# Graph network on one core: the relation stage in order of relations, with destination rows scattered to that order by the gated unit

### What does this kernel compute?

```python
edge_index = jnp.stack([src, dst])
h = jnp.maximum(_layernorm(x), 0.0);  x = x + L0(h, edge_index)             # two Chebyshev convolutions
h = jnp.maximum(_layernorm(x), 0.0);  x = x + L1(h, src, dst)               # gated unit, layer norm
h = jnp.maximum(_layernorm(x), 0.0);  x = x + L2(h, src, dst, edge_type_4)  # relations, below
h = jnp.maximum(_layernorm(x), 0.0);  x = x + L3(h, edge_index)             # neighbour sum, projections

def L2(feat, src, dst, etypes, W_rel, film_rel, h_bias, loop_w):     # 4 relations
    hW = jnp.einsum('nd,rdo->rno', feat, W_rel)
    hF = jnp.einsum('nd,rdo->rno', feat, film_rel)
    m, fw = hW[etypes, src], hF[etypes, dst]
    gamma, beta = fw[:, :128], fw[:, 128:]
    m = jax.nn.relu(gamma * m + beta)
    h = jax.ops.segment_sum(m, dst, num_segments=N)
    return h + h_bias + feat @ loop_w
```

### What does the change do?

A new stage `Order`, woven into the first phase, counts the edges of each relation on the chip and gives each edge a place in an order by relations, every relation padded to whole tiles (104 tiles in place of 100). It scatters one small record for each edge (the row to fetch, the row where its message goes) to a table in memory, with 100 indirect DMAs (`put`), which stand in GpSimd's order after the gathers of d0a's sixth block. The gated unit first fills a table `rows_in_order` with zeros (26 stores) and then scatters its destination rows to it, with four indirect DMAs to a destination block. `Film` runs over 26 blocks in the new order: one gather in place of two for the source rows, a plain load for the destination rows, no masks, one product for each tile with weights at an offset that TensorE reads into a register, and messages scattered to order of destinations. The destinations' own update moves from `Film` to d2, which now normalizes and transposes its rows, and s3 gathers its rows once in place of a load and a gather. The shares of the weave in phase c and a buffer depth in phase a (`D2`) change too.

```diff
--- before.py
+++ after.py
-    DX, DY, DH, D2, G = 13, 5, 2, 4, 2
+    DX, DY, DH, D2, G = 13, 5, 2, 2, 2
...
+class Order(Stage):
...
+    def room_free(self, eng):
+        eng.wait_ge(self.link, 12)
+        eng.wait_ge(self.sided, 1)
...
+        def put(b):
+            pool.wait_ge(self.cleared, 16)
+            pool.wait_ge(self.link, 12)
+            for i in range(c.tiles):
+                nc.gpsimd.indirect_dma_start(
+                    out=c.order_table, out_offset=bass.IndirectOffsetOnAxis(ap=self.at[:, i:i + 1], axis=0),
+                    in_=self.record[:, i], in_offset=None, bounds_check=c.order_table.shape[0] - 1,
+                    oob_is_err=False).then_inc(self.placed, 16)
+
+        return [(13, put)]
...
+        def records(b):
+            link = c.at_src[:, :, 1].bitcast(I32)
+            nc.vector.scalar_tensor_tensor(self.parts[:, 0:T], link, float(HALO - c.first_node_row), c.src_row[:, :], ALU.add, ALU.subtract)
+            nc.vector.scalar_tensor_tensor(self.parts[:, T:2 * T], link, float(c.order_tiles * P), self.place[:, :], ALU.add, ALU.subtract)
+            nc.vector.tensor_scalar(self.record[:, :, 1], c.slot_of[:, :], HALO, None, ALU.add).then_inc(self.between, 1)
+            dve.wait_ge(self.between, 8)
+            for k in range(2):
+                part = self.parts[:, k * T:(k + 1) * T]
+                last = nc.vector.scalar_tensor_tensor(part, link, float(c.wide), part, ALU.is_lt, ALU.mult)
+            last.then_inc(self.between, 1)
+            dve.wait_ge(self.between, 9)
+            nc.vector.scalar_tensor_tensor(self.record[:, :, 0], self.parts[:, 0:T], float(c.first_node_row), c.src_row[:, :], ALU.add, ALU.add)
+            nc.vector.tensor_tensor(c.third_at[:, :], self.parts[:, T:2 * T], self.place[:, :], ALU.add).then_inc(self.link, 1)
...
+        def wipe(i):
+            if i == 0:
+                sp.wait_ge(self.wiped, 1)
+                for b in range(self.c.order_tiles // TPB):
+                    sp.dma_start(slot_rows(self.c.rows_in_order, b, P), self.y[:, self.YD - 1]).then_inc(self.emptied, 16)
...
-        return [(9, power)]
+        def spread_out(i, half):
+            b = self.d(i)
+            if b is not None:
+                if b == 0 and half == 0:
+                    pool.wait_ge(self.emptied, 16 * (self.c.order_tiles // TPB))
+                pool.wait_ge(self.s["y"], i + 1)
+                for t in (2 * half, 2 * half + 1):
+                    k = b * TPB + t
+                    self.nc.gpsimd.indirect_dma_start(
+                        out=self.c.rows_in_order, out_offset=bass.IndirectOffsetOnAxis(ap=self.c.side_at[0:SIDE, k:k + 1], axis=0),
+                        in_=self.y[0:SIDE, i % self.YD, t], in_offset=None, bounds_check=self.c.rows_in_order.shape[0] - 1,
+                        oob_is_err=False).then_inc(self.spread_out.of(b), 16)
...
+        return [(9, power), (13, lambda i: spread_out(i, 0)), (14, lambda i: spread_out(i, 1))]
...
                 self.stored.wait(dve, i - self.YD)
+                if self.d(i - self.YD) is not None:
+                    self.spread_out.wait(dve, self.d(i - self.YD))
+            if i == self.YD - 1:
+                dve.wait_ge(self.emptied, 16 * (c.order_tiles // TPB))
             nc.vector.tensor_tensor(self.y[0:n, i % self.YD], self.zn[0:n, i % self.GD], self.x[0:n, i % self.XD], ALU.add).then_inc(s["y"], 1)
...
@@ -1859,117 +2085,80 @@
 
...
-        return [(2, load), (6, load_rel), (12, lambda b: store(0, self.s_out, b)), (13, lambda b: store(1, self.d_out, b)), (14, store_msg)]
+                sp.wait_ge(self.norm_ready[1], b - self.DR + 1)
+            sp.dma_start(self.x(1, b), slot_rows(self.c.rows_in_order, b, P)).then_inc(self.brought[1].of(b), 16)
+
+        def store(b):
+            sp.wait_ge(self.y_ready, b + 1)
+            sp.dma_start(slot_rows(self.s_out, b, P), self.y[:, b % self.DY]).then_inc(self.stored.of(b), 16)
+
+        return [(1, load), (12, store)]
...
-                i = b * TPB + t
                 nc.gpsimd.indirect_dma_start(
-                    out=self.xs[:, b % self.DX, t], out_offset=None, in_=self.table,
-                    in_offset=bass.IndirectOffsetOnAxis(ap=c.src_row[:, i:i + 1], axis=0),
...
+                    in_offset=bass.IndirectOffsetOnAxis(ap=c.order[:, b * TPB + t, 0:1], axis=0),
...
+
+        def send(b):
+            pool.wait_ge(self.msg_ready, b + 1)
             for t in range(TPB):
-                i = b * TPB + t
                 nc.gpsimd.indirect_dma_start(
-                    out=self.xs[:, b % self.DX, t], out_offset=None, in_=self.mend,
...
-                    bounds_check=self.mend.shape[0] - 1, oob_is_err=False).then_inc(self.mended.of(b), 16)
-
-        return [(2, mend), (0, bring)]
...
-        def mask(k, b):
-            dve.wait_ge(self.hT_ready[k], b + 1)
-            if k == 0:
-                self.rel_loaded.wait(dve, b)
-            if b >= 1:
-                dve.wait_ge(self.multiplied[k], b)
-            for q in range(NREL):
-                last = nc.vector.scalar_tensor_tensor(self.hm[k][:, q], self.rel[:, b % self.DR], float(q), self.hT[k][:, b % self.DH],
-                                                      ALU.is_equal, ALU.mult)
-            last.then_inc(self.masked[k], 1)
...
@@ -2030,40 +2220,40 @@
                 last = nc.tensor.transpose(self.p_t[:, t * P:(t + 1) * P], self.hn[k][:, b % self.DN, t], c.ident[:, :])
             last.then_inc(self.turned[k], 1)
 
-        def update(k, b):
-            pe.wait_ge(self.hT_ready[k], b + 1)
-            if k == 1:
-                pe.wait_ge(self.y_ready[0], b + 1)
-            elif b >= 1:
-                pe.wait_ge(self.y_ready[1], b)
+        def update(b):
...
             for t in range(TPB):
-                last = nc.tensor.matmul(self.p_u[:, t * P:(t + 1) * P], self.hT[k][:, b % self.DH, t * P:(t + 1) * P],
+                last = nc.tensor.matmul(self.p_u[:, t * P:(t + 1) * P], self.hT[0][:, b % self.DH, t * P:(t + 1) * P],
                                         c.weights["loop_w"][:, :], start=False, stop=t == TPB - 1)
-            last.then_inc(self.updated[k], 1)
...
+
+        def weights_at(b, t):
+
+            i = b * TPB + t
+            return pe.value_load(c.relation_at[0:1, i:i + 1], min_val=0, max_val=(NREL - 1) * P)
 
         def relate(b):
-            pe.wait_ge(self.masked[0], b + 1)
+            pe.wait_ge(self.hT_ready[0], b + 1)
             if b >= 1:
                 pe.wait_ge(self.ms_ready, b)
             for t in range(TPB):
-                for q in range(NREL):
-                    last = nc.tensor.matmul(self.p_m[:, t * P:(t + 1) * P], self.hm[0][:, q, t * P:(t + 1) * P],
-                                            c.weights["w_rel"][:, q * P:(q + 1) * P], start=q == 0, stop=q == NREL - 1)
+                last = nc.tensor.matmul(self.p_m[:, t * P:(t + 1) * P], self.hT[0][:, b % self.DH, t * P:(t + 1) * P],
+                                        c.weights["w_rel"][:, bass.ds(weights_at(b, t), P)], start=True, stop=True)
             last.then_inc(self.multiplied[0], 1)
 
         def films(b):
-            pe.wait_ge(self.masked[1], b + 1)
+            pe.wait_ge(self.hT_ready[1], b + 1)
             if b >= 1:
                 pe.wait_ge(self.gb_ready, b)
             for t in range(TPB):
-                for q in range(NREL):
-                    last = nc.tensor.matmul(self.p_f[:, t * 2 * P:(t + 1) * 2 * P], self.hm[1][:, q, t * P:(t + 1) * P],
-                                            c.weights["w_film"][:, q * 2 * P:(q + 1) * 2 * P], start=q == 0, stop=q == NREL - 1)
+                last = nc.tensor.matmul(self.p_f[:, t * 2 * P:(t + 1) * 2 * P], self.hT[1][:, b % self.DH, t * P:(t + 1) * P],
+                                        c.weights["w_film"][:, bass.ds(weights_at(b, t) * 2, 2 * P)], start=True, stop=True)
             last.then_inc(self.multiplied[1], 1)
 
-        return [(10, relate), (10, lambda b: update(0, b)), (8, lambda b: turn(0, b)), (11, films), (11, lambda b: update(1, b)),
-                (9, lambda b: turn(1, b))]
+        return [(10, relate), (10, update), (8, lambda b: turn(0, b)), (11, films), (9, lambda b: turn(1, b))]
 
 
...
+                             fetch=(x, lambda i: c.side_row[0:SIDE, i:i + 1]), keep=dram.d_x0, window_after=st["order"].room_free, sums=c.msg, update=W["W1_0"], bias=B["b1"], relu=True, out=dram.d_h1)
         st["s0b"] = RowStage(w, c, e, "s0b", P, E, before=st["d0a"], source=dram.s_h1, mend=(dram.d_h1, c.mend_at), norm=False,
...
@@ -2396,6 +2592,10 @@
                 plan.append(("s0a", ahead + E + i))
             else:
                 plan.append((name, i))
+            if name == "totals1":
+                plan.append(("order", 12))
+            if name == "d0a" and i == 5:
+                plan.append(("order", 13))
...
                 plan += [("norms", i), ("s0a", ahead + i), ("same", i)]
```

(173 more changed lines are left out.)

141 lines of the change are left out of this document (72 added, 69 removed).

### Where does the old version spend its time?

One profiled execution on the slowest core, in us unless ns is written; L12 is line 12 of the kernel. 1 busy time (PEld: TensorE's weight loads), 2 busy tenths in 40 slices (PEclk: granted clock), 3 DMA queues, 4 the chain that ended last, 5 costly groups with the idle time before them and its releaser, 6 DMA issues. The chain is left out here.

```text
span 2748.1 us, 52500 instructions
## 1 busy us (share of the span) xinstructions
PE 2298.4 (84%) x14940; PEld 1869.4 (68%) x14940; DVE 2156.6 (78%) x8553; ACT 1953.4 (71%) x4986; POOL 1239.0 (45%) x1193
## 2 busy tenths in 40 slices
PE   5668886887899588999999999689999998877763
PEld 1257765776789455667677666578889998767653
DVE  9878886774577289998888999888888887898641
ACT  1268886885577588988787898666666667789641
POOL 7767776727600488321111122356444200077176
PEclk9979998999999699999999999789999999999887
DMA  4466656868898355554444444444444436965762
GB/s 118 126 174 181 178 163 191 243 195 245 243 241 230 117 151 168 170 161 132 143 129 142 124 155 141 130 134 123 132 132 130 118 100 190 301 176 162 195 192 68
DMA packets 586010, 449.70 MB, mean 164 GB/s; under 512 B 48778, under 2 KB 487045, under 8 KB 585716
## 3 DMA queue, kind: packets, MB, share of 16 engines
q1 hardware_dynamic: 552948, 414.75, 51.4%
q0 software_dynamic: 32768, 31.53, 5.3%
HBM read 285.17 MB, written 181.84 MB: 170 GB/s over the span
## 5 line engine op out<-in xcount | busy, mean ns | idle before, releaser
L234 POOL TENSOR_TENSOR b_g_ln_rstd<-b_g_ln_var,minus_half 128x4 f32<-128x4 f32 x126 | 153.3, 1216 | 494.7 <-DVE b_g_ln_var L218 494.7
L442 POOL DMA_INDIRECT c_arena<-d_x,at_src x100 | 99.7, 997 | 272.9 <-DMA c_arena<-s_x 244.9
L442 POOL DMA_INDIRECT n_rows<-d_x,at_src x100 | 111.8, 1118 | 210.4 <-DMA n_rows<-s_x 182.9
L1839 PE MATMUL b_p_y<-b_center,b_g_eT 128*128 128x128 f32 x1008 | 197.6, 278 | 7.1 <-DVE b_g_eT L1668 7.1
L1840 PE MATMUL b_p_y<-b_center,b_g_nT 128*128 128x128 f32 x1008 | 196.3, 277 | 0.0
L1780 ACT ACTIVATE b_g_zn<-b_p_y,b_g_ln_rstd 128x128 f32<-128x128 f32 x504 | 143.8, 373 | 56.2 <-POOL b_g_ln_rstd L234 56.2
L2061 PE MATMUL c_p_f<-n_rows,c_arena 128*128 128x256 f32 x800 | 176.8, 379 | 0.0
L1839 PEld LDWEIGHTS b_p_y<-b_center,b_g_eT 128*128 128x128 f32 x1008 | 153.8, 191 | 31.0 <-DVE b_g_eT L1668 26.8
L1731 ACT ACTIVATE b_g_h<-b_g_h,n_shift,n_rstd 128x128 f32<-128x128 f32 x392 | 162.1, 506 | 12.0 <-DMA b_g_h<-n_x 12.0
L246 ACT ACTIVATE n_rows<-n_rows,n_n_ln_shift,n_n_ln_rstd 128x128 f32<-128x128 f32 x392 | 161.3, 492 | 4.2 <-DVE n_n_ln_shift L240 2.8
L2061 PEld LDWEIGHTS c_p_f<-n_rows,c_arena 128*128 128x128 f32 x800 | 150.1, 190 | 19.4
(11 more groups left out here) (294 smaller groups left out, 7726.1 us busy)
## 6 DMA issues: line engine op xcount, KB each, us to landing
n_x<-a_n_y SPq DMA_DIRECT2D x98, 256.0 KB
b_g_h<-n_x SPq DMA_DIRECT2D x98, 256.0 KB, 3.2
b_g_x<-n_x SPq DMA_DIRECT2D x98, 256.0 KB, 3.5
n_x<-b_g_y SPq DMA_DIRECT2D x98, 256.0 KB, 2.0
n_rows<-n_x SPq DMA_DIRECT2D x98, 256.0 KB, 3.2
a_n_x<-in_x SPq DMA_DIRECT2D x97, 256.0 KB, 4.4
out<-c_n_y SPq DMA_DIRECT2D x97, 256.0 KB, 3.6
a_e_window<-msg SPq DMA_DIRECT2D x56, 256.0 KB, 3.8
```

What stands on the lines that cost most here:

```text
L234: self.nc.gpsimd.tensor_tensor(self.part(self.m.rstd, b)[:, 0], self.part(self.m.var, b)[:, 0], minus_half[0:self.rows, :], ALU.pow).then_ ...
L442: nc.gpsimd.indirect_dma_start(out=self.x(b)[:, t], out_offset=None, in_=table, in_offset=bass.IndirectOffsetOnAxis(ap=column(b * TPB + t) ...
L1839: nc.tensor.matmul(to, self.eT[:, i % self.ED, part], c.center[:, :], start=True, stop=False)
```

### What were the times without the change?

| | before |
|---|---|
| Median of three executions | 2752.27 us |
| Profiled execution | 2749.81 us |
| Its span | 2748.1 us |
| TensorE (PE) busy | 2298.4 us, 84% |
| VectorE (DVE) busy | 2156.6 us, 78% |
| ScalarE (ACT) busy | 1953.4 us, 71% |
| GpSimd (POOL) busy | 1239.0 us, 45% |
| DMA packets | 586010, 449.70 MB, mean 164 GB/s |

### What was predicted before the run?

The prediction took TensorE to bound Film before the change, and GpSimd's gathers to pace d0a in phase a. Its terms, 95 + 10 - 70, gave +35 us, less what ordering smooths out elsewhere: 2775 us, range 2695 to 2835.

### Faster or slower?

Run time went up by 1.5%.

The kernel takes 2792.36 us (median of four executions, 2786.27 to 2794.73) where the kernel before takes 2751.92 us on the same chip (with a fourth execution added to the three): a ratio of 1.0146, 95% interval 1.0127 to 1.0165, so 1.5% slower. The profiled execution has a span of 2793.0 us. TensorE is busy for 127 us less than before, 2171.7 us, and GpSimd for 214 us more, 1452.8 us.

What follows compares the result with a forecast made beforehand.

Steps and rivals of the forecast that it cites:

- The stall: Phase a, d0a: 128 us of scatter issue ahead of later gathers, less 30 us hidden, stalls all engines about 95 us.
- 30 us that the blocks gathered ahead would hide: Phase a, d0a: a lead of some six blocks at 5 us hides 30 of the 128 us of issue.
- Film was to fall by 120 us: Film, phase c: falls by about a quarter, some 120 us of 500, before ScalarE and VectorE bind.
- 20 put back for register reads: Film: TensorE reads eight registers per block, a cost no row shows; 20 us allowed.
- forecast gain of 70 for phase c: Phase c, with Film, d2 and s3: gains about 70 us.
- The stage after Film (d2) was to grow by 70 us: d2: normalization, transpose and product for 28 blocks, plus more node blocks, make it about 70 us longer.
- the next (s3) was to give back 35 to 40: s3: with fewer node blocks, it gives back about 35 to 40 us.
- The strongest way to the other side: Phase c reaches its engines' balance: Film and s3 gain 170 us, d2's extra work hides beneath its DMA; about 2690 us.
- lose 10 us to the zero stores: Gated unit, phase b: 26 zero stores (6.8 MB) delay the first loads by about 10 us.
- the forecast on its 112 scatters: Gated unit, phase b: the 112 scatters fall into idle time of GpSimd.
- The sum of the terms: Whole kernel: 95 + 10 - 70, or +35 us, before what ordering smooths out elsewhere.
- what ordering smooths out elsewhere: Whole kernel, last step: an amount taken off the +35 us, giving the forecast of 2775 us.

### Why was the prediction right?

**The direction, the range and the main cause were right.** The forecast was 2775 us, with 2695 to 2835 as the range and 0.62 for slower; measured were 2792.36 us against 2751.92. The cause is where 100 scatters of records stand in GpSimd's order: between the gathers of the sixth and the seventh block of d0a, the destination stage of phase a. In this stage GpSimd started an indirect DMA every 1.28 us, for a gather of rows and for a scatter of records alike. The stage already used all of that: a block's four gathers took 5.1 us, and its compute 5 (9.9 us for two blocks). The scatters ran from 452.8 to 581.5 us, VectorE waited 106.2 us at one go for the next rows, and as every engine's order is fixed, TensorE and ScalarE stood still with it. That is the hole. With these scatters moved to a stretch where GpSimd was idle, and nothing else changed, the kernel took 2673.7 us, 2.95% less than before the change. The change as such is a gain; this one placement turned it into a loss.

**It is the amount of issue ahead of the gathers, not the lump.** With the scatters laid four by four between the gathers the hole went, but two blocks took 20.6 us in place of 9.9, and the kernel took 2773.3 us, only 19 us less.

**The stall was put at 95 us; phase a lost 115.** The prediction took 128 us of issue less 30 us that the blocks gathered ahead would hide. The first was exact, and the second nearly so: from the first scatter to the end of ScalarE's work 27.6 us passed. It left out the restart. From the last scatter's end to the next work of ScalarE another 8.3 us went by, for four gathers, their landing and VectorE's statistics, so ScalarE's hole was 109.3 us. The ordering itself adds 4.7 us, which is what phase a keeps when the scatters stand elsewhere.

**Film was to fall by 120 us, with 20 put back for register reads; it fell by 141.6, from 548.7 to 407.1.** The forecast gain of 70 for phase c comes out only with these 20 taken off, so Film's net gain was put at 100 and was 42 too small. The reason given held: TensorE no longer binds (86 in place of 99 of 100 us) and ScalarE does, at 94. The size was off because ScalarE could be filled further than was allowed: it was busy for 348.4 of 548.7 us before and for 369.1 of 407.1 after, with five node blocks more in this stage. The 20 us for the reads came close: with weights at fixed offsets, so that TensorE reads no register, Film took 385.9 us, 18 to 21 less than in the runs with the reads, and ScalarE was busy for 98.7 of 100 us. But no row stood behind that 20, so its fit is luck.

**The stage after Film (d2) was to grow by 70 us and grew by 78.6; the next (s3) was to give back 35 to 40 and gave back 20.7.** Together with Film, phase c gained 83.7 us where 70 were forecast, so an error of 42 in Film met errors of 9 and 17 the other way. The strongest way to the other side, a gain of 170 us from Film and s3 with d2's extra work hidden beneath its DMA, failed at its second half: Film and s3 gained 162 us, but d2's new work and its six node blocks more didn't hide. No run separates the two.

**The gated unit was to lose 10 us to the zero stores, and lost 13.1.** With the 26 stores sent out two or three at a time, the unit took 822.8 us against 823.2 before the change. That also bears out the forecast on its 112 scatters: they cost nothing that shows. The 10 us do not come out of the rates they were taken from, though: at the highest rate that the prediction had before it, 291 GB/s, 6.8 MB take 23 us and not 10, and ScalarE did wait 22.8 us for the first load behind the stores. What the rows show of the rest: near that point ScalarE had stood still before the change too, for 7.8 us, waiting for VectorE. So the size came near by luck.

**The step that failed is the last.** The sum of the terms was +35 us, and the forecast took off 12 "for what ordering smooths out elsewhere". No row stood behind that. The stages' measured differences (115.4 + 13.1 - 83.7 = 44.8 us) make up the whole difference of the profiled spans, 44.9 us, so no such gain is left over; the medians differ by 40.4 us. That the sum came near is in part luck: phase a was put 20 us too low, the gated unit 3 too low and the gain of phase c 14 too low, which together leaves 10.

### What carries over to other kernels?

Before work is added to an engine's queue, look at how full that queue is at that place, not at the engine's share of the whole span: GpSimd was busy 45% of the time, but it had no slack in the stage that got 100 more issues, and 128 us of slack 300 us later. Count indirect DMAs by instructions, not by bytes. When one stage gets lighter, price the stages that take over its work and the next engine in line, and add up the terms as they stand, without a discount that no row supports.

### What did the runs show of the hardware?

- In phase a an indirect DMA that scatters 128 records of 8 bytes takes as long on GpSimd as one that gathers 112 rows of 512 bytes: 0.98 us busy and 1.28 to 1.29 us from one to the next in both. While it did nothing but scatters of records, DMA moved 1 GB/s. The Trainium skill, "DMA: Bandwidth & Descriptors", section "Anatomy of one DMA — SWDGE (gpsimd) path", calls the descriptor generation "small, variable" and puts most of a transfer's fixed 2 us into the write receipt. That is the latency of one transfer, which no run here splits up; for many indirect DMAs in a row the trace differs from "small": each costs 1.28 us of GpSimd's queue, and the trace doesn't show how much of it is descriptor generation.
- Register reads on TensorE for weight offsets left 61 us of gaps ahead of the weight loads of 200 products (27.4 and 33.8 us), 0.3 us for each on average; without the reads 3.7 us were left there. Of this, 18 to 21 us in all, 0.1 us for each of 208 reads, came through to the time. The Trainium skill, "Runtime: NRT & Kernel Launch", section "Instruction fetch mechanics", gives about 200 ns for a load of one sequencer register from memory; the gaps here, for a read from SBUF, are of that order.
- In the hole TensorE's granted clock was 0.50, the lower level of 1.2 GHz, after it had stood idle. The bias product of the first block behind it took 0.63 us, and 0.38 us in the next block.
- A store of 256 KB took SyncE's queue 0.97 us where 26 of them stood in a row with the DMA engines full (share 1.03), and the two loads right behind took 0.84 and 0.90 us; the loads just ahead of them took 0.33 to 0.51 us.
